# A new instruction order, stage lags and PSUM bank plan for a two-layer graph attention pipeline

**Profile.** How to read it: one execution, slowest core, us unless ns; L and a number is a source line. 1 busy time by engine, 2 the same in 40 slices (tenths; PEclk the granted TensorE clock), 3 DMA queues, 4 the chain that set the end, 5 groups by cost and what they waited for, 6 DMA issues and landing times.

```text
span 2362.9 us, 82437 instructions
## 1 busy us (share of the span) xinstructions
PE 2257.5 (96%) x30016; PEld 1832.1 (78%) x30016; DVE 2062.3 (87%) x5580; ACT 2133.4 (90%) x6027; POOL 2006.5 (85%) x2133
## 2 busy tenths in 40 slices
PE   4799999999999999999999999999999999999973
PEld 2578888877878878888888887888888888788762
DVE  5679999999999999999999998999999999899963
ACT  4699999999999999999999999999999999999962
POOL 5678888888988988988888888888888888888863
PEclk8899999999999999999999999999999999999996
DMA  6447767676676776767767777677676676776643
GB/s 169 81 83 124 124 120 125 117 128 121 121 126 119 123 129 115 124 124 120 121 121 129 120 122 128 114 124 131 112 126 125 118 122 122 127 123 120 113 82 63
DMA packets 950390, 280.97 MB, mean 119 GB/s; under 512 B 879073, under 2 KB 949473, under 8 KB 949986
## 3 DMA queue, kind: packets, MB, share of 16 engines
q1 hardware_dynamic: 946816, 273.32, 66.4%
q10 hardware_dynamic: 3170, 2.37, 0.3%
HBM read 40.12 MB, written 16.78 MB: 24 GB/s over the span
## 4 chain that ended last, share of the span: by engine, by line
PE 72%; POOL 6%; ACT 5%; DMA 3%; issue 3%; DVE 1%; SPq 1%; ACTq 0%; POOLq 0%; DVEq 0%
PE bank L475 56%; PE bank L576 8%; PE bank L543 5%; ACT p L775 2%; DMA yT<-x_rows 1%; DMA pT<-p1h 1%; PE bank L526 1%; POOL p0h L1222 1%; PE bank L506 1%; POOL x_rows L1222 1%; POOL p1h L1222 1%; POOL o_rows L1222 1%; ACT L775 1%; POOL x2b L1323 1%; POOL edge_rows L1247 1%
## 5 line engine op out<-in xcount | busy, mean ns | idle before, releaser
L989 DVE TENSOR_TENSOR pm<-pT,bank 128x4096 f16<-128x4096 f16 x256 | 570.3, 2269 | 3.3 <-DMA pT<-p0h 3.3
L475 PE MATMUL bank<-wv,xT 128*128 128x512 f16 (+1 forms) x2304 | 460.1, 345 | 0.0
L775 ACT ACTIVATE p<-bank,p_nmax 128x128 f32<-128x128 f32 x1024 | 365.2, 388 | 4.1 <-DVE p_nmax L980 3.4
L475 PE MATMUL bank<-yT,w 128*128 128x256 f16 x3072 | 358.5, 274 | 7.2 <-DMA yT<-x_rows 4.7
L1222 POOL TENSOR_TENSOR p0h<-p,p0h 128x512 f16<-128x512 f32 x256 | 298.5, 1166 | 59.6 <-ACT p0h L848 59.4
L475 PE MATMUL bank<-w,h 128*128 128x256 f16 x3072 | 347.4, 273 | 0.2 <-POOL h L1222 0.2
L475 PEld LDWEIGHTS bank<-wv,xT 128*128 128x128 f16 x2304 | 213.7, 98 | 163.0 <-issue 17.7
L475 PEld LDWEIGHTS bank<-yT,w 128*128 128x128 f16 x3072 | 296.1, 98 | 45.2 <-issue 10.5
L475 PEld LDWEIGHTS bank<-w,h 128*128 128x128 f16 x3072 | 301.4, 98 | 35.9 <-issue 0.3
L1222 POOL TENSOR_TENSOR h<-h_f,h 128x512 f16<-128x512 f32 (+1 forms) x257 | 300.7, 1170 | 25.4 <-ACT h L744 21.5
L762 ACT ACTIVATE p<-p,p_nmax 128x128 f32<-128x128 f32 x1024 | 318.6, 393 | 0.7 <-DVE p_nmax L974 0.7
(11 more groups left out here) (107 smaller groups left out, 5001.2 us busy)
## 6 DMA issues: line engine op xcount, KB each, us to landing
x_sb<-in_x_dram SPq DMA_DIRECT2D x64, 256.0 KB, 3.0
adj_i<-in_adj_dram SPq DMA_DIRECT2D x128, 128.0 KB, 2.7
out_dram<-x2b SPq DMA_DIRECT2D x64, 256.0 KB, 2.6
xT<-x_rows SPq DMA_TRANSPOSE x128, 3.1
pT<-p0h SPq DMA_TRANSPOSE x128, 4.7
oT<-o_rows SPq DMA_TRANSPOSE x128, 3.1
pT<-p1h SPq DMA_TRANSPOSE x128, 5.9
p<-in_L_gnn_W_dram ACTq DMA_DIRECT2D x1, 1024.0 KB, 5.8
```

What stands on the lines that cost most here:

```text
L475: last = nc.tensor.matmul(o, l, r, start=(first and k == 0), stop=(final and k == len(todo) - 1))
L775: last = nc.scalar.activation(p0[r % 2][:, g, c], ps(f"s0_{r}")[:, at:at + P], ACT.Exp, bias=p0_nmax[:, r, g, c:c + 1], accum_out=p0_sum[: ...
L989: V_.tensor_tensor(pm0[g][:, s], pT0[g][:, s].unsqueeze(1).broadcast_to([P, REL, HEADS, P]), edges[:, g].unsqueeze(2).broadcast_to([P, REL ...
```

**Starting point.**

| | before |
|---|---|
| median of 3 runs | 2362.34 us (2361.5 to 2366.05) |
| profiled execution, its own time | 2364.65 us |
| span of its profile | 2362.9 us |
| mean granted TensorE clock | 0.981 |
| TensorE matmuls busy | 2257.5 us (96%), 30016 instructions |
| ScalarE busy | 2133.4 us (90%) |
| VectorE busy | 2062.3 us (87%) |
| GpSimd busy | 2006.5 us (85%) |

**Task.**

```python
def layer0(src, adj, ...):                       # 8 heads of 32, R = 4, FF = 1024
    q, k = heads(src @ Wq + bq), heads(src @ Wk + bk)
    attn = softmax(q @ k.T / sqrt(32))
    out = sum((attn * (adj == r)) @ heads(src @ Wv[r] + bv[r]) for r in range(4))
    x = ln(src + out @ Wo + bo) * g1 + beta1
    return ln(x + gelu(x @ W1 + b1) @ W2 + b2) * g2 + beta2

def layer1(f, adj, ...):
    e = leaky_relu(heads(f @ Wq) @ heads(f @ Wk).T, 0.2)
    h = softmax(where(adj > 0, e, -9e15)) @ heads(f @ Wv)
    out = concat([ln(h) * g1 + b1, f]) @ Wffn.T
    return ln(out) * g2 + b2 + f
```

**Patch.** Each engine's `steps` gets a new order of the same calls, and some calls move over the boundary of a step, so that their lag differs by one (`hidden(., 0)` on TensorE, `attention_high_1` on ScalarE, `by_edge_type` and others on VectorE). `PE_BANKS` follows TensorE's new order with a new choice of banks. `DEPTH`, the number of steps that follow the 64, is 6 in place of 7, as the largest lag is now 6. No operation is changed. Parts of ScalarE's and VectorE's lists are left out of the diff below.

```diff
--- before.py
+++ after.py
@@ -24,42 +24,42 @@
-DEPTH = 7
+DEPTH = 6
...
 PE_BANKS = [
-    ("h_0", 0, 3, "h_gelu", 4, 1),
-    ("h_1", 2, 3, "h_gelu", 4, 2),
-    ("h_2", 4, 3, "h_gelu", 4, 3),
-    ("k1", 1, 4, "k1_sb", 1, 1),
-    ("q1", 5, 4, "q1_sb", 1, 1),
-    ("o0_0", 1, 2, "o0_added", 2, 1),
-    ("s1_0", 5, 4, "p1_max", 4, 1),
-    ("s1_1", 0, 4, "p1_max", 4, 2),
+    ("h_1", 5, 3, "h_gelu", 4, 2),
+    ("h_2", 6, 3, "h_gelu", 4, 3),
+    ("k1", 3, 4, "k1_sb", 1, 1),
+    ("q1", 0, 4, "q1_sb", 1, 1),
+    ("o0_0", 5, 2, "o0_added", 2, 1),
+    ("s1_0", 0, 4, "p1_max", 4, 1),
+    ("s1_1", 3, 4, "p1_max", 4, 2),
     ("s1_2", 2, 4, "p1_max", 4, 3),
-    ("s1_3", 3, 4, "p1_max", 4, 4),
-    ("o0_1", 6, 2, "o0_added", 2, 2),
-    ("h_3", 4, 3, "h_gelu", 4, 4),
-    ("s0_0", 6, 1, "p0_exp", 4, 1),
-    ("s0_1", 1, 1, "p0_exp", 4, 2),
-    ("s0_2", 5, 1, "p0_exp", 4, 3),
-    ("s0_3", 0, 1, "p0_exp", 4, 4),
-    ("o1_0", 7, 5, "o1_scaled", 2, 1),
-    ("v0_0", 2, 1, "v0_lo", 4, 1),
-    ("v0_1", 4, 1, "v0_lo", 4, 2),
-    ("o1_1", 3, 5, "o1_scaled", 2, 2),
-    ("v0_2", 7, 1, "v0_lo", 4, 3),
-    ("v0_3", 3, 1, "v0_lo", 4, 4),
-    ("edges", 6, 1, "p0_masked", 4, 4),
-    ("y0", 2, 2, "x1_ready", 1, 1),
-    ("f", 1, 3, "x2_ready", 1, 1),
+    ("s1_3", 1, 4, "p1_max", 4, 4),
+    ("o0_1", 4, 2, "o0_added", 2, 2),
+    ("h_3", 6, 3, "h_gelu", 4, 4),
+    ("s0_0", 7, 1, "p0_exp", 4, 1),
+    ("s0_1", 5, 1, "p0_exp", 4, 2),
+    ("s0_2", 4, 1, "p0_exp", 4, 3),
+    ("s0_3", 3, 1, "p0_exp", 4, 4),
+    ("o1_0", 0, 5, "o1_scaled", 2, 1),
+    ("o1_1", 2, 5, "o1_scaled", 2, 2),
+    ("v0_0", 6, 1, "v0_lo", 4, 1),
+    ("v0_1", 1, 1, "v0_lo", 4, 2),
+    ("v0_2", 0, 1, "v0_lo", 4, 3),
+    ("v0_3", 2, 1, "v0_lo", 4, 4),
+    ("y0", 7, 2, "x1_ready", 1, 1),
+    ("f", 5, 3, "x2_ready", 1, 1),
+    ("w", 7, 5, "out_ready", 1, 1),
+    ("edges", 1, 1, "p0_masked", 4, 4),
+    ("k0", 3, 0, "k0_sb", 1, 1),
+    ("q0", 2, 0, "q0_sb", 1, 1),
     ("v1", 4, 4, "v1_lo", 1, 1),
-    ("w", 7, 5, "out_ready", 1, 1),
-    ("k0", 5, 0, "k0_sb", 1, 1),
-    ("q0", 3, 0, "q0_sb", 1, 1),
+    ("h_0", 0, 2, "h_gelu", 4, 1),
@@ -410,16 +410,14 @@
                 def steps(n):
-                    if live(n - 3):
-                        transpose_attention_0(n - 3)
                     if live(n - 4):
                         load_adj1(n - 4)
-                    if live(n - 7):
-                        store(n - 7)
                     if live(n - 1):
                         transpose_x(n - 1)
                     if live(n - 6):
                         transpose_attention_1(n - 6)
+                    if live(n - 1):
+                        load_adj0(n - 1)
                     if live(n):
                         load_x(n)
                     if live(n - 2):
@@ -433,8 +431,10 @@
                     if live(n - 5):
                         transpose_probs_1(n - 5, 0)
                         transpose_probs_1(n - 5, 1)
-                    if live(n):
-                        load_adj0(n)
+                    if live(n - 2):
+                        transpose_attention_0(n - 2)
+                    if live(n - 6):
+                        store(n - 6)
 
                 rows_from_x(0)
                 load_weight(sp, "wk0")
@@ -650,12 +650,11 @@
                 def steps(n):
                     if live(n - 3):
-                        hidden(n - 3, 0)
                         hidden(n - 3, 1)
                         hidden(n - 3, 2)
                     if live(n - 4):
-                        queries_keys_1(n - 4, "k1", wk1)
-                        queries_keys_1(n - 4, "q1", wq1)
+                        queries_keys_1(n - 4, 'k1', wk1)
+                        queries_keys_1(n - 4, 'q1', wq1)
                     if live(n - 2):
                         attend_0(n - 2, 0)
                     if live(n - 4):
@@ -668,28 +667,29 @@
                         scores_0(n - 1)
                     if live(n - 5):
                         attend_1(n - 5, 0)
+                        attend_1(n - 5, 1)
                     if live(n - 1):
                         value_biases_0(n - 1, (0, 1))
                         values_0(n - 1, 0)
-                    if live(n - 5):
-                        attend_1(n - 5, 1)
-                    if live(n - 1):
+                        value_biases_0(n - 1, (2, 3))
                         values_0(n - 1, 1)
-                        value_biases_0(n - 1, (2, 3))
-                        transpose_edges(n - 1)
                         values_0(n - 1, 2)
                         values_0(n - 1, 3)
                     if live(n - 2):
                         output_projection(n - 2)
                     if live(n - 3):
                         feed_forward(n - 3)
-                    if live(n - 4):
-                        values_1(n - 4)
                     if live(n - 5):
                         last_product(n - 5)
+                    if live(n - 1):
+                        transpose_edges(n - 1)
                     if live(n):
-                        queries_keys_0(n, "k0", wk0)
-                        queries_keys_0(n, "q0", wq0)
+                        queries_keys_0(n, 'k0', wk0)
+                        queries_keys_0(n, 'q0', wq0)
+                    if live(n - 4):
+                        values_1(n - 4)
+                    if live(n - 2):
+                        hidden(n - 2, 0)
 
                 pe.wait_ge(s_const, CONSTANTS)
                 pipeline(steps)
@@ -854,59 +854,55 @@
                 def steps(n):
-                    if live(n - 6):
-                        attention_high_1(n - 6)
                     if live(n - 2):
                         probs_high_0(n - 2, 2)
                         exp_0(n - 2, 3)
-                    if live(n - 5):
-                        leaky_1(n - 5, 2)
-                    if live(n - 2):
+                        values_high_0(n - 2, 0)
                         probs_high_0(n - 2, 3)
+                        values_high_0(n - 2, 1)
                         values_high_0(n - 2, 2)
                     if live(n - 5):
                         exp_1(n - 5, 0)
                     if live(n - 3):
                         x1_high(n - 3)
+                    if live(n - 2):
+                        values_high_0(n - 2, 3)
                     if live(n - 5):
                         exp_1(n - 5, 1)
                         exp_1(n - 5, 2)
-                    if live(n - 2):
-                        values_high_0(n - 2, 3)
+                        probs_high_1(n - 5, 0)
+                        probs_high_1(n - 5, 1)
+                    if live(n - 4):
+                        x2_high(n - 4)
+                    if live(n - 5):
...
@@ -914,18 +910,23 @@
                         leaky_1(n - 4, 1)
                     if live(n - 3):
                         gelu(n - 3, 3)
+                    if live(n - 2):
+                        attention_high_0(n - 2)
+                    if live(n - 3):
                         hidden_high(n - 3, 3)
-                    if live(n - 2):
-                        attention_high_0(n - 2)
                     if live(n - 1):
                         exp_0(n - 1, 0)
-                        values_high_0(n - 1, 0)
+                    if live(n - 4):
+                        leaky_max_1(n - 4)
+                    if live(n - 1):
                         probs_high_0(n - 1, 0)
                         exp_0(n - 1, 1)
-                        values_high_0(n - 1, 1)
+                    if live(n - 4):
+                        leaky_1(n - 4, 2)
+                    if live(n - 1):
                         probs_high_0(n - 1, 1)
-                    if live(n - 4):
-                        leaky_max_1(n - 4)
+                    if live(n - 5):
+                        attention_high_1(n - 5)
                     if live(n - 1):
                         exp_0(n - 1, 2)
...
@@ -1125,76 +1126,72 @@
                     if live(n):
                         max_0(n, 0)
-                    if live(n - 3):
-                        max_1(n - 3, 3)
-                    if live(n):
                         max_0(n, 1)
                     if live(n - 4):
                         recip_1(n - 4)
                         attention_scaled_1(n - 4)
+                        statistics('o1', n - 4)
+                        aggregate('o1', n - 4)
                     if live(n):
                         max_0(n, 2)
                     if live(n - 4):
-                        statistics("o1", n - 4)
-                        aggregate("o1", n - 4)
+                        attention_normed_1(n - 4)
                     if live(n):
                         max_0(n, 3)
+                    if live(n - 3):
+                        negated_max_1(n - 3)
+                    if live(n - 1):
+                        residual_0(n - 1)
+                        statistics('y0', n - 1)
+                    if live(n - 2):
```

(211 more changed lines are left out.)

3 lines of the change are left out of this document (removed).

**Outcome.** Slower: a run takes 0.68% more time than it did.

The changed kernel takes 2379.76 us (median of 4 runs, 2376.54 to 2380.62). Its ratio to the kernel before is 1.0068, with a 95% interval of 1.0051 to 1.0086: it is slower, by 0.7%, or about 16 us. The ratio is taken over all runs of both kernels, so it differs a little from the quotient of the medians (2379.76 against 2362.26 us for the four runs beside it, 17.5 us). The kernel before was timed again beside the later runs, and their ratios are to those times.

The account below looks back on a forecast made before the run. The prediction took TensorE to bound the kernel, busy 797.87 of 800 us in the middle. From 2362.3 us it took 5 us between steps and 3 us at the ends, giving 2354 us, range 2332 to 2384 us.

Parts of the forecast that it names:

- TensorE bounds the kernel and its work is unchanged: Middle 800 us: TensorE busy 797.87 us, other engines with 42 to 89 us to spare; every matmul stays as it was.
- Half of the 9.4 us lost between steps comes back, 5 us: Between TensorE's steps, 374.29 to 2190.67 us: 52 steps lose 9.4 us against 34.75 us each; half returns, -5 us.
- The near miss it named: GpSimd's edge types (2.47 us in one chain) stand ahead of the second layer's probabilities; put last, those transposes start earlier.
- the 42 us that the prediction called spare: Low end of the 42 to 89 us that ScalarE, VectorE and GpSimd have to spare in the middle 800 us.
- The ends give 3 us: First and last pairs: TensorE idles 44.5 us of the first 100; less blocking in order gives -3 us.
- the saved step is only that of the store: At the ends: hidden(0) crossing the step's boundary only relabels; TensorE's own stage lags stay, so only the store's step goes.
- The strongest way to the other side, a bank that comes free too late in every step, 2384 us: TensorE's banks: one freed 0.35 us late in each of 64 steps adds 22 us to 2362, giving 2384 us.
- two banks: attend_1's banks, needed one product earlier by the second pair of value biases; y0's bank, taken by w in the same step.

**Why the prediction was wrong.**

The forecast was 2354 us, faster with a chance of 0.52; measured were 2379.76 us, slower by 0.68% (0.51 to 0.86%).

**The main cause** is the order of ScalarE's list. ScalarE makes two things that TensorE needs in each step: the copy of the second layer's queries q1, and the high part of the rows x2, which the second layer reads transposed. After the change ScalarE waits in each step for the normed rows of the second layer's attention (56.8 us in 64 waits; before it was 27.8 us in 7). Behind that it has no pause up to the copy of q1, and it converts the next input rows, which nobody needs soon, ahead of that copy. So q1 and the transposed x2 reach TensorE late: its waits ahead of the second layer's scores (which need q1) and of its queries and keys (which need x2) grew from 0.024 to 0.242 us per step, while the mean step grew by 0.26 us (34.93 to 35.19 us). The waits ahead of the first layer's scores and the last product grew by 0.153 us as well, and those ahead of other jobs shrank by about 0.09 us.

Runs show the cause. With ScalarE's conversion of the next input rows alone back in its old place the kernel took 2367.31 us (1.0019 of the kernel before), with its conversion of the normed attention rows alone put back 2369.54 us (1.0030), with both 2366.59 us (1.0013, 1.0003 to 1.0022); the changed kernel stands at 1.0068. TensorE's new order and the new banks were left in place. In the full pipeline, from the start of pair 10 to that of pair 63, the change had lost 15.1 us, and the two calls took back 10.8. The other 4.5 us of their gain come from the first ten pairs, where the change had lost only 0.4.

**TensorE bounds the kernel and its work is unchanged: right.** The shortest distances from the start of one of its jobs to the start of the next sum to 34.71 us a step before and 34.72 us after.

**Half of the 9.4 us lost between steps comes back, 5 us, and new waits add nothing to the sum: the step that failed.** The near miss it named did go: TensorE's waits ahead of the second layer's product of probabilities and values (`attend_1`) fell from 0.078 to 0.007 us per step, 0.07 x 53 = 4 us. That this is due to GpSimd's edge types, now last in their step, is not shown, as no run moved them alone. But the sum took the removal of one wait for the balance of all. New waits stood beside the sum as a risk, with no term in it, and the same 53 steps took 15.1 us more, most of it from new waits for what ScalarE delivers. The prediction never followed ScalarE's list. ScalarE was 90% busy, in the 800 us in the middle for 758 us: the 42 us that the prediction called spare are 1.8 us a step, and putting a single call of 0.6 us elsewhere changed the time by 12 us.

**The ends give 3 us: too much.** The first ten pairs took 0.4 us longer, the last pair's way to its last product 1.5 us less, and the stretch behind that 0.9 us more. That the saved step is only that of the store was right.

**The strongest way to the other side, a bank that comes free too late in every step, 2384 us: the time was near by luck, as the mechanism was another.** The prediction named two banks. The weight and bias products of the first layer's values, which take over the banks of `attend_1`, waited 0.001 us per step. The last product takes the bank of the first layer's output projection, which is free when VectorE has made the normed rows x1; these rows ended 1.63 us of its waits in 44 steps, 0.04 us each or about 2 us in all. With one of VectorE's value calls moved behind the making of x1, so that x1 came earlier in the step, these waits fell to 0.30 us and the kernel became slower, 2398.71 us, mostly since TensorE then waited 0.258 us per step for another bank, that of the last value product, which VectorE read later. So banks can cost that much in this kernel, but in the changed kernel they don't. The range of 2332 to 2384 us held the measured time; the direction was wrong.

**What stays open.** With both ScalarE calls put back, 4.3 of the 15.1 us remain. The trace shows waits ahead of the last product (0.093 us per step, or 4.1 us in 44 steps, of which x1 ends 1.5 us and the landing of the transposed attention rows most of the rest) and of the last quarter of the feed-forward's hidden layer (0.069), and no run took them away. How much of ScalarE's new wait is due to the order of its own list and how much to VectorE's normalization of the second layer's attention, which takes 0.9 us longer in each step, was not separated: putting the ScalarE call back passes both by. No run put the old list of VectorE, GpSimd or SyncE back. Why the two calls also shorten the first ten pairs stays open.

**What to carry to other kernels.**

When an engine is 99.7% busy (797.87 of 800 us here), a new order can win little and lose much: for each job of that engine, follow the list of the engine that feeds it, and ask what now stands ahead of the feeder. Put calls that nobody needs soon into the feeder's gaps, not ahead of an urgent copy; one such call of 0.6 us was worth 12 us here, 8 of them in the full pipeline. Waits of 0.2 us in each of 64 steps hardly show in a list of waits. The distance from the start of a job to its start some fifty pairs later shows them (1851.4 against 1866.5 us); the count of matmuls in one fixed stretch shows that there is a loss, but here it gave anything from 118 to 296 matmuls, or 9 to 22 us, as the stretch was shifted by 12 us.

**What the runs showed of the hardware.**

The same VectorE operation, which normalizes the second layer's attention, got slower by its neighbour. Its group before and after (out<-in, count | busy, mean ns of one | idle before):

```profile
L1060 DVE TENSOR_SCALAR o<-o,ln_mean 128x256 f32<-128x256 f32 x128 | 97.7, 805 | 25.0 <-POOL ln_mean L1281 24.6
```

```profile
L1061 DVE TENSOR_SCALAR o<-o,ln_mean 128x256 f32<-128x256 f32 x128 | 154.7, 1248 | 56.3 <-POOL ln_mean L1278 56.3
```

The timelines of VectorE and GpSimd in the kernel before, then in the changed one:

```profile
1218.88 1.57 DVE L1060 TENSOR_SCALAR o<-o,ln_mean 128x256 f32<-128x256 f32 x2 [0.40 <-POOL ln_mean L1281]
...
1219.12 1.19 POOL L1222 TENSOR_TENSOR p0h<-p,p0h 128x512 f16<-128x512 f32 x1 [0.27 <-ACT p0h L848]
```

```profile
1225.44 2.52 DVE L1061 TENSOR_SCALAR o<-o,ln_mean 128x256 f32<-128x256 f32 x2 [0.90 <-POOL ln_mean L1278]
...
1225.38 1.16 POOL L1219 TENSOR_TENSOR p0h<-p,p0h 128x512 f16<-128x512 f32 x1
1226.49 1.32 POOL L1269 TENSOR_TENSOR x_sb<-x_sb,bo_row 128x512 f32<-128x512 f32 x1
```

In the kernel before the first of the two starts ahead of GpSimd's operation and takes 0.41 us in the trace, the second 1.25 us, up to about 0.15 us behind the end of GpSimd's 1.2 us. In the changed kernel GpSimd starts first and `residual_bias_0`, moved there, follows at once: both take long, 1.24 and 1.36 us. It is so over the whole run. Of the 128, 60 are long (over 1.2 us) before and 121 after, and the others take 0.40 to 0.42 us. No short one starts while a GpSimd operation runs; all long ones but two do, and each ends 0.15 us behind the end of a GpSimd operation (0.146 to 0.157 us). The Trainium skill, "SBUF — State Buffer", section "Who interferes with whom", says that a `tensor_scalar` of VectorE in a two-port mode and a GpSimd operation exclude each other, and that the one issued first holds the ports for its whole instruction. No row tells the mode of this operation, but else the trace agrees: who starts first decides, and the long ones end at a fixed distance behind their neighbour, whether they take 1.24 or 1.36 us. Over 64 pairs that is 154.7 - 97.7 = 57.0 us of VectorE's time; VectorE's smaller operation on the negated maxima (`negated_max_1`) gave back 48.6 - 32.1 = 16.5 us.
